# Query tails from DRAM, and another order of the loads on the sync queue of a cross-attention kernel

## The diff under test

The tails are read from the queries in DRAM within `load_stack`, in four small loads for a stack instead of two copies out of the stack in SBUF, so that every wait on a stack counts eight loads. In the body of a batch the sync queue takes another order (stack of the half ahead, context, maxima, mask parts, masks, ...), and GpSimd splits the mask right after its first work of the batch.

```diff
--- before.py
+++ after.py
@@ -877,7 +877,7 @@
             maxparts_ready mt_done nm_ready b_done exp_done pv_done o_act ot_done recip_done on_ready nt_done nt_act wo_done x3_ready stat_done mean_ready
             var_ready rstd_ready ln_done ln_scaled y_ready x2b_ready v1_zero o_zero out_done zeros_ready count_done flag_ready turn""".split()}
         EARLY, NCONST = 16 * 3, 16 * 6
-        LOADED, STACK = 16 * 4, 16 * 6
+        STACK = 16 * 8
         MASK_IN = 16 * (2 * TILES + 1)
         K_OUT = 16 * len(K_PART)
 
@@ -955,6 +955,17 @@
             eng.wait_ge(S[name + "_mid"], n)
             alu.tensor_tensor(dst[:, 2, :], rest, dst[:, 1, :], ALU.subtract).then_inc(S[name + "_ready"], 1)
 
+        def load_ctx(eng, b):
+            eng.dma_start(ctx_t[:, :, :], d["ctx_t"][b].rearrange("(c p) s -> p c s", p=P)).then_inc(S["ctx_in"], 16)
+
+        def load_mask(eng, b, par):
+            for t in range(TILES):
+                first = t * P % L
+                eng.dma_start(mask[par][0:L - first, t, :], d["mask"][b, 0, first:L]).then_inc(S[f"mask_in{par}"], 16)
+                eng.dma_start(mask[par][L - first:P, t, :], d["mask"][b, 0, 0:P - L + first]).then_inc(S[f"mask_in{par}"], 16)
+            eng.dma_start(mask[par][:, TILES, :], d["mask"][b, 0, L - TAIL:L].unsqueeze(0).broadcast_to([HK, TAIL, S2]))\
+              .then_inc(S[f"mask_in{par}"], 16)
+
         @block.sync
         def _(sp):
             def need(sem, value):
@@ -974,20 +985,17 @@
                     to = slice(p * HALF_P, p * HALF_P + BLK)
                     src = q_blocks[b].rearrange("k (h e r) l -> h k e (r l)", h=4, e=HEAD)[2 * j + p]
                     sp.dma_start(qst[i][to, :, :].rearrange("e u c -> e (u c)"), src).then_inc(S[f"kst_in{i}"], 16)
+                for p in range(2):
+                    to = slice(p * HALF_P, p * HALF_P + BLK)
+                    rows = q_blocks[b].rearrange("k (h e r) l -> h r k e l", h=4, e=HEAD)[2 * j + p]
+                    for a in range(2):
+                        sp.dma_start(qtail[i][to, 2 * p + a, :], rows[a * GQ + GQ - 1, :, :, L - TAIL:L])\
+                          .then_inc(S[f"kst_in{i}"], 16)
                 need(S["k_out"], K_OUT * (b + 1))
                 for p in range(2):
                     to = slice(p * HALF_P, p * HALF_P + BLK)
                     src = k_blocks[b].rearrange("(j a p) k e s -> j p (k e) a s", j=2, a=2, p=2)[j, p]
                     sp.dma_start(kst[i][to, :, 0:S2], src).then_inc(S[f"kst_in{i}"], 16)
-
-            def load_tails(b, par, j):
-
-                i = slot(par, j, 0)
-                need(S[f"kst_in{i}"], (b - par) * (STACK // 2) + LOADED)
-                for p in range(2):
-                    to = slice(p * HALF_P, p * HALF_P + BLK)
-                    sp.dma_start(qtail[i][to, 2 * p:2 * p + 2, :], qst[i][to, :, QC - TAIL:QC])\
-                      .then_inc(S[f"kst_in{i}"], 16)
 
             def load_negmax(m, par, j):
 
@@ -1011,29 +1019,16 @@
                 for n in range(3):
                     sp.dma_start(mask3[i][:, n, :], mp_dram[i, :, n * SUB:(n + 1) * SUB, :]).then_inc(S["mask3_in"], 16)
 
-            def load_ctx(b):
-                sp.dma_start(ctx_t[:, :, :], d["ctx_t"][b].rearrange("(c p) s -> p c s", p=P)).then_inc(S["ctx_in"], 16)
-
-            def load_mask(b, par):
-                for t in range(TILES):
-                    first = t * P % L
-                    sp.dma_start(mask[par][0:L - first, t, :], d["mask"][b, 0, first:L]).then_inc(S[f"mask_in{par}"], 16)
-                    sp.dma_start(mask[par][L - first:P, t, :], d["mask"][b, 0, 0:P - L + first]).then_inc(S[f"mask_in{par}"], 16)
-                sp.dma_start(mask[par][:, TILES, :], d["mask"][b, 0, L - TAIL:L].unsqueeze(0).broadcast_to([HK, TAIL, S2]))\
-                  .then_inc(S[f"mask_in{par}"], 16)
-
-            load_mask(0, 0)
+            load_mask(sp, 0, 0)
             sp.wait_ge(S["kv_done"], 3)
-            load_ctx(1)
+            load_ctx(sp, 1)
             sp.wait_ge(S["dve_set"], KST01_SET)
             sp.wait_ge(S["kparts_ready"], 1)
+            sp.wait_ge(S["pool_set"], MASK_SET)
             store_keys(0)
             load_stack(0, 0, 0)
             load_stack(0, 0, 1)
-            sp.wait_ge(S["pool_set"], MASK_SET)
-            load_tails(0, 0, 0)
-            load_tails(0, 0, 1)
-            load_mask(1, 1)
+            load_mask(sp, 1, 1)
             for i in range(2):
                 sp.dma_start(mp_dram[i, :, L:3 * SUB, :].rearrange("k l s -> l k s"), mask3[i][0:2, :, :]).then_inc(S["mp_out"], 16)
             sp.wait_ge(S["mparts_ready"], 1)
@@ -1041,24 +1036,23 @@
             sp.wait_ge(S["kparts_ready"], 2)
             store_keys(1)
             load_stack(1, 1, 0)
-            load_tails(1, 1, 0)
             load_negmax(0, 0, 0)
 
             def body(b, par):
-                if not is_at(b, B - 1, B - 2):
-                    need(S["kv_done"], 3 * b + 6)
-                    load_ctx(b + 2)
                 if not is_at(b, B - 1):
                     need(S["b_done"], 2 * UNITS * b)
                     load_stack(b + 1, 1 - par, 1)
                 if not is_at(b, B - 1, B - 2):
+                    need(S["kv_done"], 3 * b + 6)
+                    load_ctx(sp, b + 2)
+                load_negmax(2 * b + 1, par, 1)
+                if not is_at(b, B - 1):
+                    need(S["mparts_ready"], b + 2)
+                    load_mask3(b + 1, 1 - par)
+                if not is_at(b, B - 1, B - 2):
                     need(S["max_done"], 2 * STEPA * (b + 1))
                     need(S["mparts_ready"], b + 1)
-                    load_mask(b + 2, par)
-                load_negmax(2 * b + 1, par, 1)
-                if not is_at(b, B - 1):
-                    load_tails(b + 1, 1 - par, 1)
-
+                    load_mask(sp, b + 2, par)
                 need(S["x3_ready"], b)
                 sp.dma_start(x2b[:, :], x2_dram[b]).then_inc(S["x2_in"], 16)
                 if not is_at(b, B - 1, B - 2):
@@ -1066,16 +1060,11 @@
                     store_keys(b + 2)
                     need(S["b_done"], 2 * UNITS * b + UNITS)
                     load_stack(b + 2, par, 0)
-                if not is_at(b, B - 1):
-                    load_negmax(2 * b + 2, 1 - par, 0)
-                    need(S["mparts_ready"], b + 2)
-                    need(S["b_done"], 2 * UNITS * b)
-                    load_mask3(b + 1, 1 - par)
-                if not is_at(b, B - 1, B - 2):
-                    load_tails(b + 2, par, 0)
                 if not is_at(b, 0):
                     need(S["y_ready"], b)
                     sp.dma_start(out[b - 1], y_out[:, :]).then_inc(S["out_done"], 16)
+                if not is_at(b, B - 1):
+                    load_negmax(2 * b + 2, 1 - par, 0)
 
             over_batches(sp, body)
             need(S["y_ready"], B)
@@ -1129,6 +1118,9 @@
 
             def body(b, par):
                 max_parts(2 * b + 1)
+                if not is_at(b, B - 1):
+                    pool.wait_ge(S["mp_out"], 16 * b + 48)
+                    mask_parts(b + 1, 1 - par)
                 if not is_at(b, B - 1, B - 2):
                     keys_stored(b + 1)
                     k_parts(b + 2, par)
@@ -1138,8 +1130,6 @@
                     normalise(b - 1)
                 if not is_at(b, B - 1):
                     max_parts(2 * b + 2)
-                    pool.wait_ge(S["mp_out"], 16 * b + 48)
-                    mask_parts(b + 1, 1 - par)
                 pool.wait_ge(S["x2_in"], 16 * b + 16)
                 nc.gpsimd.tensor_tensor(x2b[:, :], x2b[:, :], bo[:, :], ALU.add).then_inc(S["x2b_ready"], 1)
 
@@ -1287,7 +1277,7 @@
             for chunk in range(3):
                 for c in range(CH):
                     keys_values(1, chunk, c, ps_b[:, chunk, :])
-            pe.wait_ge(S["kst_in0"], LOADED)
+            pe.wait_ge(S["kst_in0"], STACK)
             for step in range(STEPA):
                 scores_a(0, step, 0, 0, STACK)
             pe.wait_ge(S["pool_set"], MASK_SET)
@@ -1295,7 +1285,7 @@
             pe.wait_ge(S["pick_set"], 2)
             count_mask(0, (v_act, 2))
             pe.wait_ge(kv_act, 6)
-            pe.wait_ge(S["kst_in1"], LOADED)
+            pe.wait_ge(S["kst_in1"], STACK)
             for step in range(STEPA):
                 scores_a(1, step, 1, 1, STACK)
                 if step == STEPA // 2:
@@ -1310,7 +1300,7 @@
                     pe.wait_ge(S["v_act"], 2 * b + 2)
                 pe.wait_ge(S["negmax_in"], 64 * n + 64)
                 if more:
-                    pe.wait_ge(S[f"kst_in{ahead}"], (b + par) * (STACK // 2) + LOADED)
+                    pe.wait_ge(S[f"kst_in{ahead}"], (b + par) * (STACK // 2) + STACK)
                 step = 0
 
                 def step_a():
```

## The computation

```python
def _gqa_forward(hidden_state, encoder_hidden_state, encoder_attention_mask, Wq, bq, Wk, bk, Wv, bv, Wo, bo, gamma, beta):
    q = hidden_state @ Wq + bq
    k = encoder_hidden_state @ Wk + bk
    v = encoder_hidden_state @ Wv + bv
    ...
    scores = jnp.einsum('bkgld,bksd->bkgls', q, k) * scale
    scores = scores + encoder_attention_mask[:, :, None, :, :]
    attn = jax.nn.softmax(scores, axis=-1)
    out = jnp.einsum('bkgls,bksd->bkgld', attn, v)
    out = out.transpose(0, 3, 1, 2, 4).reshape(b, l, H)
    out = out @ Wo + bo
    x = out + hidden_state
    mu = jnp.mean(x, axis=-1, keepdims=True)
    var = jnp.var(x, axis=-1, keepdims=True)
    return (x - mu) * jax.lax.rsqrt(var + EPS) * gamma + beta
```

## Baseline

| what | value |
|---|---|
| median of 3 runs | 3577.82 us (3568.61 to 3580.31) |
| the profiled execution | 3557.74 us, span 3556.0 us |
| PE (TensorE matmul) busy | 2511.3 us (71%) |
| DVE (VectorE) busy | 2175.4 us (61%) |
| ACT (ScalarE) busy | 1617.3 us (45%) |
| POOL (GpSimd) busy | 1052.5 us (30%) |
| DMA | 347.61 MB, mean 98 GB/s |
| idle of PE before scores_b, most of it ended by the DMA qtail<-qst | 647.9 us, of that 342.4 us |

### One profiled run, no edit

One profiled execution on the slowest core, in us unless ns is written; L12 is line 12 of the kernel. 1 busy time (PEld: TensorE's weight loads), 2 busy tenths in 40 slices (PEclk: granted clock), 3 DMA queues, 4 the chain that ended last, 5 costly groups with the idle time before them and its releaser, 6 DMA issues.

```text
span 3556.0 us, 65046 instructions
## 1 busy us (share of the span) xinstructions
PE 2511.3 (71%) x15488; PEld 824.1 (23%) x15488; DVE 2175.4 (61%) x5977; ACT 1617.3 (45%) x3787; POOL 1052.5 (30%) x906
## 2 busy tenths in 40 slices
PE   5767666557776767676767676777677767676777
PEld 2333333311121212122212121222122212121221
DVE  4888888566555555555555555656565656565660
ACT  1223222104555545455545554555555545454555
POOL 3222232042333333333333333333333323232320
PEclk8877878758888888888888888989898988888886
DMA  4245544354444443433333333333333434343310
GB/s 124 63 81 90 78 72 68 38 138 120 115 112 113 113 109 102 112 102 108 101 106 101 108 103 109 101 106 103 104 105 104 114 101 112 100 109 104 103 44 14
DMA packets 183212, 347.61 MB, mean 98 GB/s; under 512 B 85208, under 2 KB 111818, under 8 KB 180502
## 3 DMA queue, kind: packets, MB, share of 16 engines
q1 hardware_dynamic: 179984, 335.54, 38.3%
q10 hardware_dynamic: 2694, 5.78, 0.5%
HBM read 256.91 MB, written 83.55 MB: 96 GB/s over the span
## 4 chain that ended last, share of the span: by engine, by line
PE 29%; DMA 23%; issue 8%; POOL 7%; SPq 5%; ACT 5%; DVE 2%; ACTq 0%; POOLq 0%; DVEq 0%
PE ps_o L1275 9%; DMA qtail<-qst 9%; PE ps_b L1261 7%; PE ps_m L1181 6%; DMA mp_dram<-mp 6%; DMA ctx_t<-in_ctx_t 5%; ACT probs L1439 4%; PE ps_a L1212 4%; POOL zeros L1111 3%; SPq L1012 2%; SPq L989 2%; DMA mask<-mp_dram 1%; DMA nm_dram<-nm 1%; POOL y L1157 1%; PE ps_m L1240 1%
## 5 line engine op out<-in xcount | busy, mean ns | idle before, releaser
L1477 DVE CUSTOM_DVE_ANT_0 masked<-ps_a,mask 128x482 bf16<-128x482 f32 (+1 forms) x2496 | 1536.9, 655 | 1122.8 <-PE ps_a L1212 1071.7
L1439 ACT ACTIVATE probs<-ps_b 128x400 f32<-128x400 f32 (+1 forms) x3072 | 1308.9, 509 | 920.0 <-PE ps_b L1261 913.6
L1261 PE MATMUL ps_b<-qst,kst 51*128 51x400 bf16 x3072 | 824.5, 355 | 647.9 <-DMA qtail<-qst 342.4
L1212 PE MATMUL ps_a<-kst,qst 48*128 48x482 bf16 (+1 forms) x2304 | 767.2, 398 | 90.7 <-issue 71.6
L1275 PE MATMUL ps_o<-probs,v 128*9 128x400 f32 x6144 | 708.7, 536 | 0.0
L1261 PEld LDWEIGHTS ps_b<-qst,kst 51*128 51x128 bf16 x3072 | 217.9, 95 | 1316.2 <-ACT probs L1439 800.2
L949 POOL CAST max<-rowmax 128x13 bf16<-128x13 f32 x64 | 12.7, 199 | 912.0 <-DVE rowmax L1485 912.0
L1212 PEld LDWEIGHTS ps_a<-kst,qst 48*128 48x128 bf16 x2304 | 183.5, 95 | 344.5 <-DVE mx L1477 194.0
L1181 PE MATMUL ps_m<-ctx_t,wkv 128*128 128x482 f32 x360 | 232.3, 733 | 5.5 <-DMA ctx_t<-in_ctx_t 5.4
L949 POOL CAST kp<-kvt 64x1444 bf16<-64x1444 f32 x31 | 42.8, 1381 | 624.6 <-ACT kvt L1388 589.8
L1477 DVE DVE_READ_ACCUMULATOR2_ANT mx<- 128x1 f32 x2496 | 205.7, 82 | 0.0
(11 more groups left out here) (160 smaller groups left out, 2325.1 us busy)
## 6 DMA issues: line engine op xcount, KB each, us to landing
ctx_t<-in_ctx_t SPq DMA_DIRECT2D x31, 1444.0 KB, 19.6
k_blocks<-kp SPq DMA_DIRECT2D x192, 180.5 KB
kst<-k_blocks SPq DMA_DIRECT2D x128, 270.8 KB
mask<-mp_dram SPq DMA_DIRECT2D x96, 287.7 KB
mp_dram<-mp SPq DMA_DIRECT2D x32, 846.1 KB
vb<-v_dram SPq DMA_DIRECT2D x128, 200.0 KB, 4.5
mask<-in_mask SPq DMA_DIRECT2D x32, 722.0 KB
mask<-in_mask SPq DMA_DIRECT2D x32, 564.1 KB
```

The source lines that it names most:

```text
L1212: mm = nc.tensor.matmul(dst, qst[i][rows, u % 2, t * P:(t + 1) * P], kst[i][rows, u % 2, s0:s0 + n], start=True, stop=True)
L1261: mm = nc.tensor.matmul(dst[:, 0:QC], kst[i][side, u % 2, keys], qst[i][side, u % 2, :], start=True, stop=not masked, skip_group_check=True)
L1439: nc.scalar.activation(probs[s % 2][0:rows, u, :], ps_b[0:rows, (HK * s + k) % RING, 0:QC], ACT.Exp)\
L1477: nc.vector.tensor_tensor_reduce(masked[:, step % RING, 0:n], ps_a[:, step % RING, 0:n], mask[mpar][:, t, s0:s0 + n], 1.0, -3e38, ALU.add, ...
```

## On the chip

The edit cost 6.4% of the run time.

The changed kernel takes 3797.81 us in the median (3790.52 to 3814.52) against 3573.22 us for the kernel before on the same chip: ratio 1.0636, 95% interval 1.0588 to 1.0685. It is slower by 225 us.

What follows compares the result with a forecast made beforehand. The prediction gave TensorE the largest busy share and targeted its wait at each batch's start: first context matmul after 14 us instead of 20, 6 us saved in 30 batches, 180 us, giving 3398 us, range 3330 to 3480.

Steps and rivals of the forecast that it cites:

- Mid-batch the added mask-part write and the masks run beside work whose data is loaded long ahead, so I add nothing: Middle of each batch: the moved mask-part write and mask loads were counted as costing nothing.
- The wait at the start goes: Start of each batch: TensorE's 12.60 us standstill disappears, because the mask parts are sent about 40 us earlier.
- The context is issued some 5 us after the point at which TensorE stops: Batch start: context load, now behind the stack load, goes out after stack issues of 2.15 and 2.65 us and tail issues.
- The four tail issues: Sync queue at batch start: issuing the four small tail loads takes about 1 us, ahead of the context.
- 9 us for the context with the stack beside it: Batch start: context landing time estimated at 9 us, against 6.7 us shortest and 21.4 us median seen before.
- the rival that was named: Context still takes 20 us while TensorE waits: 5 us more in each of 30 batches, 3728 us; chance of slower 0.06.
- The mask parts sharing bandwidth with some 5 MB issued behind them: Batch start, kernel before: reading of TensorE's 12.60 us wait, at a DMA share of 0.89 and clock of 0.52.
- the tails did not end the wait at the start: Batch start, kernel before: the profile row names the tails, but they are needed only five steps later.

## Looking back

### Why the prediction was wrong

**The main cause of the loss.** The change moved the seven mask loads, 2.9 MB, from the start of a batch to its middle, right ahead of the key stores. In the batch that was followed, the stores and the stack load that waits for them took until 1174.57; the row maxima, without which TensorE cannot begin the next batch, stand behind them on the one queue and went out 25 us after ScalarE had them. TensorE waited 15.39 us for them, and as the queue then came late to the context load, 10.69 us more. With the masks alone put back to the batch's start, the changed kernel took 3394.7 us instead of 3797.8, and the maxima went out 6.3 us after they were ready.

**"Mid-batch the added mask-part write and the masks run beside work whose data is loaded long ahead, so I add nothing": the step that failed.** It asked which data TensorE needs in mid-batch, and not what the queue still has to pass on before the next batch. The stack was loaded ahead; the maxima cannot be, since they come out of the half before. It put at nothing what cost 403 us. The 6.4 us mask-part write was not the main culprit, as it keeps its new place in the run of 3394.7 us.

**"The wait at the start goes": wrong, for two reasons.** The mask parts, which had ended it, did stop doing so: they landed at 1152.73, 31 us before TensorE went on. But the maxima took their place (390.6 us in 27 waits from 1000 to 3600 us, 14.5 us each). And with all data in place, context first and masks at the start, TensorE still stood without a releaser at each batch's start: 208.3 us in 28 stops, 4.3 to 4.7 us in every second batch and 9.0 to 13.0 us in the others, where the loop of two batches begins again. At one of these it stood 9.05 and then 3.93 us, about the 12.60 us of the kernel before. The instruction queues were busier just then. The Trainium skill ("Runtime: NRT & Kernel Launch", Instruction fetch mechanics) says that a taken branch out of the fetched pages forces a fetch before execution can go on; the trace agrees in its nine packets of instructions in those 9 us, against three in the 13 us ahead of them, but no run here isolates it.

**"The context is issued some 5 us after the point at which TensorE stops": wrong in time, right in mechanism.** It did come behind the stack load and TensorE did wait for it, but it was issued at 1194.09, 25 us after TensorE stopped at 1168.70. The reason was the queue's lateness, not the previous batch's end. The four tail issues, for which the prediction allowed 1 us, took 3.52 us. With the context put ahead of the stack load alone the kernel took 3558.3 us, 239 less, and this wait shrank to 32.4 us in all. With the masks already at the batch's start the same move gave only 19 us, from 3394.7 to 3376.2.

**"9 us for the context with the stack beside it": right.** It landed in 7.5 us. The loss came by another way than the rival that was named, a context that still takes 20 us; that rival's 3728 us was nearer to the measurement than the forecast.

**"The mask parts sharing bandwidth with some 5 MB issued behind them": right about what TensorE waited for, wrong in the main about why it took so long.** In the kernel before, the landing records show the mask parts complete at 1071.91, and TensorE went on at 1072.32. But of the 19.5 us from their issue to their landing (median), the loads behind them account for about 4: with only a 100 KB load and the key stores behind them they still took 15.4 us, in the run with the masks put back, and with the masks right behind them 19.7. Where only a 100 KB store was issued in the 9 us behind them, in one batch of the kernel with the tails alone changed, the DMA share was 0.13 to 0.34 meanwhile, and they landed after 17.4. The context lost less by the masks behind it, 8.6 us against 7.5. What stands ahead costs more: a 9.8 KB store right behind the masks was complete only after 22.1 us. The Trainium skill ("DMA: Bandwidth & Descriptors", Queues, rings and completion order) states that each DMA engine consumes a ring's descriptors in ring order; the 22.1 us agree, as the last mask landed just before the store was complete. Why the mask parts are this slow almost alone stays open.

**The tails: not in the sum, but a gain.** With the tails from DRAM alone the kernel took 3481.1 us, ratio 0.9763. It leaves out two copies and a wait that stood between the mask parts and the context; that this gave the gain is not shown, as the wait at a batch's start shrank only from 12.7 to 11.2 us of some 3 us a batch in all. The prediction held that the tails did not end the wait at the start, and this is right: with the tails loaded elsewhere the wait stayed, and the trace names the mask parts in 22 of its 29 cases.

That the forecast of 3398 us equals the time with the masks put back (3394.7 us) is luck in part: the start wait did not go entirely, and the tails brought a gain that was not counted.

### What to carry to other kernels

On an in-order queue, place a bulk load by what comes behind it, not by when its own data is needed: right behind it there should be no store whose completion the queue, or another engine, waits for, until the bulk has drained (here 32.4 us from the first mask's issue to the last landing in the changed kernel). Before a reordering, list for each engine the item of the queue that cannot be made early (here the row maxima, out of the half before), and walk the queue backwards from it. A wait that ends on a DMA may hide another, here one of 4 to 13 us, so taking it away need not bring back its whole time.

### What the runs showed of the hardware

- A 9.8 KB store right behind 2.9 MB of loads on the same queue was complete only after 22.1 us (median of 24 batches 21.4); with the masks elsewhere the same round trip took 3.8 us. A 1.44 MB load with the same 2.9 MB behind it landed in 8.6 us, against 7.5 without them; three loads of 288 KB each, the mask parts, had landed after 19.7 us with it behind them, against 15.3 without.
- Behind the masks issuing itself is slow: the x2b load took 6.82 us to issue against 1.15 with the masks elsewhere, six key stores 11.48 against 6.03.
- After the waits TensorE works at a lower clock, so they cost more than their length. The stretch of the changed kernel around the two waits (PE, PEld, DVE, ACT and POOL busy, granted clock, DMA share, GB/s):

```profile
1167.00:1184.00 17.00, 1.44 (x14) 0.40 (x14) 2.23 (x8) 1.37 (x4) 0.73 (x1) 0.66 0.30 75
1184.00:1190.00 6.00, 5.70 (x26) 1.40 (x30) 3.61 (x12) 3.83 (x9) 3.52 (x5) 0.50 0.10 26
1190.00:1202.00 12.00, 1.31 (x9) 0.39 (x2) 0.32 (x2) 0.00 (x0) 9.74 (x5) 0.50 0.59 175
1202.00:1215.00 13.00, 12.64 (x34) 2.96 (x33) 4.64 (x15) 3.71 (x9) 0.00 (x0) 0.56 0.00 0
```

After the first wait TensorE works at 0.50 of full speed (1.2 GHz), and a scores_b matmul takes 0.51 us where it took 0.34 just before the wait. The clock stays near 0.50 through the second wait and beyond. In the kernel before it was 0.52 from 1060 to 1080 us, behind its one wait. The mean context matmul rose from 733 to 824 ns over the run.
- With the data early, TensorE's stop at a batch's start has no releaser in the profile: 4.3 to 4.7 us in every second batch, 9.0 to 13.0 us in the others, where the loop begins again. At one of the latter the instruction queues moved nine packets in 9 us, against three in the 13 us ahead of it.
